# Index gathers and scatters from GpSimd for the second half of x and of the result

### What is the reference?

```python
x = x + tanh(g_xattn) * cross_attention(layernorm(x), ctx, Wq, Wk, Wv, Wo, bo)
xn = layernorm(x)
vals, idx = top_k(xn @ router_w.T, 2)
g = sigmoid(vals); g = g / (g.sum() + 1e-10)
for e in range(8):
    ge = sum(g where idx == e)
    y += ge * ((silu(xn @ w_gate[e]) * (xn @ w_up[e])) @ w_down[e])
out = x + tanh(g_ffn) * y
```

### What does the change do?

The second half of `x` is read by four gathers, one for each of the four row groups. A gather takes 128 row numbers from one column of `row_of`, which GpSimd fills with an iota, and brings one row of 512 bytes to each partition. The gathers stand ahead of all other work of GpSimd. The plain load on ScalarE's queue is gone. The second half of the result is written by four scatters with the same row numbers, issued by GpSimd after its last sum; the plain stores on the queues of SyncE and ScalarE are gone. Waits on the second half now count four transfers.

```diff
+        row_of = sb("row_of", [P, T], U32)
 ...
             sp.dma_start(out_rows[:, 0], y[:, 0]).then_inc(out_stored[0], 16)
-            sp.wait_ge(y_made, 2)
-            sp.dma_start(out_rows[:, 1, 0:2], y[:, 1, 0:2]).then_inc(out_stored[1], 16)
             sp.wait_ge(out_stored[0], 16)
-            sp.wait_ge(out_stored[1], 32)
+            sp.wait_ge(out_stored[1], 16 * T)
 
         @block.gpsimd
         def _(pool):
+            nc.gpsimd.iota(row_of[:], pattern=[[1, T]], base=S, channel_multiplier=T).then_inc(rows_made, 1)
+            pool.wait_ge(rows_made, 1)
+            for t in range(T):
+                nc.gpsimd.indirect_dma_start(
+                    out=x_sb[:, 1, t], out_offset=None, in_=x_flat,
+                    in_offset=bass.IndirectOffsetOnAxis(ap=row_of[:, t:t + 1], axis=0)).then_inc(in_x[1], 16)
             nc.gpsimd.memset(ident[:], 0.0).then_inc(zeroed, 1)
 ...
-                pool.wait_ge(in_x[b], 16)
+                pool.wait_ge(in_x[b], 16 if b == 0 else 16 * T)
 ...
             add_pair(Q - 3)
 
+            for t in range(T):
+                pool.wait_ge(y_made, 2 + t // 2)
+                nc.gpsimd.indirect_dma_start(
+                    out=out_flat, out_offset=bass.IndirectOffsetOnAxis(ap=row_of[:, t:t + 1], axis=0),
+                    in_=y[:, 1, t], in_offset=None).then_inc(out_stored[1], 16)
+            pool.wait_ge(out_stored[1], 16 * T)
+
         @block.scalar
 ...
             act.dma_start(x_sb[:, 0], x_rows[:, 0]).then_inc(in_x[0], 16)
-            act.dma_start(x_sb[:, 1], x_rows[:, 1]).then_inc(in_x[1], 16)
 ...
-            act.wait_ge(y_made, 3)
-            act.dma_start(out_rows[:, 1, 2:T], y[:, 1, 2:T]).then_inc(out_stored[1], 16)
-            act.wait_ge(out_stored[1], 32)
```

More of the change, by code:

```diff
@@ L73, in gated_cross_attention_and_top2_experts @@
     out_rows = out.rearrange("b (p t) d -> p b t d", t=T)
+    x_flat = x.rearrange("b s d -> (b s) d")
+    out_flat = out.rearrange("b s d -> (b s) d")
     ctx_rows = ctx.rearrange("b m d -> (b m) d")
@@ L172, in gated_cross_attention_and_top2_experts @@
         out_stored = [sem(f"out_stored{b}") for b in range(B)]
-        zeroed, blank_made = sem("zeroed"), sem("blank_made")
+        zeroed, blank_made, rows_made = sem("zeroed"), sem("blank_made"), sem("rows_made")
         ident_made, center_made = sem("ident_made"), sem("center_made")
@@ L555, in statistics @@
             def statistics(b):
-                dve.wait_ge(in_x[b], 16)
+                dve.wait_ge(in_x[b], 16 if b == 0 else 16 * T)
                 for t in range(T):
@@ L879, in turn_tokens @@
             def turn_tokens(b):
-                pe.wait_ge(in_x[b], 16)
+                pe.wait_ge(in_x[b], 16 if b == 0 else 16 * T)
                 for t in range(T):
```

### What did one profiled run look like?

How to read it: one execution, slowest core, us unless ns; L and a number is a source line. 1 busy time by engine, 2 the same in 40 slices (tenths; PEclk the granted TensorE clock), 3 DMA queues, 4 the chain that set the end, 5 groups by cost and what they waited for, 6 DMA issues and landing times.

```text
span 118.9 us, 1894 instructions
## 1 busy us (share of the span) xinstructions
PE 106.4 (90%) x509; PEld 80.8 (68%) x509; DVE 92.9 (78%) x206; ACT 57.8 (49%) x110; POOL 54.6 (46%) x55
## 2 busy tenths in 40 slices
PE   6964999992899999998299999999999999999990
PEld 2454779830698768774277887877877787787880
DVE  0342499999888898799979966878868878789972
ACT  2103459350767442942364657576466674556300
POOL 6230524919035700296424719594719694621400
PEclk9999599999999999999959999999999999999999
DMA  3758100330300000000014069354143212200022
GB/s 104 251 137 285 52 0 0 92 90 3 88 0 0 0 0 6 3 0 0 0 39 143 6 192 257 114 177 146 50 133 88 54 34 88 83 5 0 0 85 97
DMA packets 8456, 8.63 MB, mean 73 GB/s; under 512 B 1064, under 2 KB 6128, under 8 KB 8448
## 3 DMA queue, kind: packets, MB, share of 16 engines
q1 hardware_dynamic: 7872, 7.61, 21.3%
q10 hardware_dynamic: 576, 0.92, 2.4%
HBM read 7.97 MB, written 0.56 MB: 72 GB/s over the span
## 4 chain that ended last, share of the span: by engine, by line
PE 52%; DVE 20%; issue 8%; DMA 6%; ACT 6%; POOL 4%; SPq 1%; DVEq 0%; POOLq 0%; ACTq 0%
PE bank L1012 28%; PE bank L1049 16%; DMA g_raw<-in_g_ffn_dram 6%; DVE hid L730 2%; DVE xn L653 2%; DVE hid_lo L734 2%; PE bank L1097 2%; PE bank L926 2%; ACT expd L451 2%; POOL top_exp L362 1%; POOL rstd L356 1%; DVE top_exp L694 1%; DVE gate_sum L700 1%; DVE row_max L602 1%; DVE row_sum L612 1%
## 5 line engine op out<-in xcount | busy, mean ns | idle before, releaser
L734 DVE TENSOR_TENSOR hid_lo<-hid,hid_hi 128x512 fp32r<-128x512 f32 x32 | 27.1, 849 | 2.1 <-ACT hid_hi L501 1.6
L730 DVE TENSOR_TENSOR hid<-bank,silu_g 128x512 f32<-128x512 f32 x32 | 22.0, 686 | 8.1 <-PE bank L1012 7.0
L1012 PE MATMUL bank<-xn2T_hi,gu_hi 128*128 128x512 f32 x64 | 26.0, 406 | 2.5 <-DVE hid L730 2.1
L495 ACT ACTIVATE silu_g<-bank 128x512 f32<-128x512 f32 x32 | 19.0, 594 | 17.6 <-PE bank L1012 17.6
L371 POOL TENSOR_TENSOR acc<-acc,weighted 128x512 f32<-128x512 f32 x14 | 19.0, 1360 | 18.1 <-DVE weighted L746 18.1
L501 ACT ACTIVATE hid_hi<-hid 128x512 fp32r<-128x512 f32 x32 | 20.0, 626 | 15.0 <-DVE hid L730 14.8
L1012 PE MATMUL bank<-xn2T_hi,gu_lo 128*128 128x512 f32 x64 | 25.6, 400 | 0.0
L1012 PE MATMUL bank<-xn2T_lo,gu_hi 128*128 128x512 f32 x64 | 25.2, 399 | 0.0
L333 POOL TENSOR_TENSOR gu_lo<-raw_gu,gu_hi 128x512 fp32r<-128x512 f32 x8 | 12.1, 1509 | 12.4 <-ACT gu_hi L436 12.4
L1012 PEld LDWEIGHTS bank<-xn2T_hi,gu_hi 128*128 128x128 f32 x64 | 12.0, 188 | 5.8 <-POOL gu_lo L333 2.5
L1049 PE MATMUL bank<-hid_hi,d_hi 128*128 128x512 f32 x32 | 14.1, 440 | 0.7 <-DVE hid_lo L734 0.6
(11 more groups left out here) (108 smaller groups left out, 143.7 us busy)
## 6 DMA issues: line engine op xcount, KB each, us to landing
gate_row<-gates_dram SPq DMA_DIRECT2D x12, 256.0 KB, 3.3
raw_gu<-in_L_ffn_w_gate_dram SPq DMA_DIRECT2D x8, 128.0 KB, 2.2
raw_gu<-in_L_ffn_w_up_dram SPq DMA_DIRECT2D x8, 128.0 KB, 2.7
raw_d<-in_L_ffn_w_down_dram SPq DMA_DIRECT2D x8, 128.0 KB, 3.6
x_sb<-in_x_dram ACTq DMA_DIRECT2D x2, 256.0 KB, 4.5
wk_sb<-in_L_xattn_Wk_dram ACTq DMA_DIRECT2D x1, 256.0 KB, 2.8
wq_sb<-in_L_xattn_Wq_dram SPq DMA_DIRECT2D x1, 256.0 KB, 4.8
wv_sb<-in_L_xattn_Wv_dram SPq DMA_DIRECT2D x1, 256.0 KB, 7.7
```

What stands on the lines that cost most here:

```text
L495: nc.scalar.activation(silu_g[:, n % 2], gate_bank[n % 2][:], ACT.Silu).then_inc(silu_done, 1)
L730: nc.vector.tensor_tensor(hid[:, n % 2], up_bank[n % 2][:], silu_g[:, n % 2], ALU.mult).then_inc(hid_done, 1)
L734: nc.vector.tensor_tensor(hid_lo[:, n % 4], hid[:, n % 2], hid_hi[:, n % 4].bitcast(F32), ALU.subtract).then_inc(hid_lo_done, 1)
L1012: mm = nc.tensor.matmul(dest[i][0][:], w[:, k, i, cols], xt[:, half], start=start, stop=stop)
```

### How fast was the old version?

| what | us |
|---|---|
| time, median of two runs | 119.81 |
| the two runs | 119.25, 120.36 |
| span of the profiled execution | 118.9 |
| TensorE busy | 106.4 (90%) |
| VectorE busy | 92.9 (78%) |
| ScalarE busy | 57.8 (49%) |
| GpSimd busy | 54.6 (46%) |

### Did it help?

The kernel now needs 6.7% more time.

The change makes the kernel slower: 127.97 us, median of two runs (127.53 and 128.42), against 119.81 us; the estimated ratio is 1.067, 95% interval 1.056 to 1.078. In the sets of runs further down, executions more than 1.5% above the fastest of the same kernel are left out of the medians and the ratios. The profiled execution after took 128.42 us with a span of 126.5 us, 7.6 us longer than the span before (118.9).

What follows compares the result with a forecast made beforehand. Bounds: the stores after the last result and the loads before the first matrix products, with TensorE 90% busy in between. Sum: 119.8 + 4.3 (end) + 0.5 (start) = 124.6 us, range 122.2 to 128.2.

Steps and rivals of the forecast that it cites:

- The forecast of the end: Stores after the last result: four scatters in a row, 1.2 us each, the last landing near 122.8, 4.3 us later.
- the two rows that were to bound it: Price of one scatter's issue on GpSimd: between a plain issue of 0.36 us and a GpSimd instruction of one microsecond.
- The forecast of the start: Loads before the first matrix products: identity ready near 6.5 us, TensorE's chain shifts 2 us, mostly swallowed; 0.5 us added.
- a slow first gather: At the start: it would break through the slack and add 2 to 3 us; no chance of its own given.
- The arrival of the gathered data: At the start: gathers issued by 6 us should land by 9, before the second half's first transpose at 11.70.

### Why the time came out above the forecast but inside its range

The main cause is the row of four index scatters on GpSimd at the end. With the scatters put in and the load left plain the kernel took 126.1 us where the unchanged kernel beside it took 118.74 (estimated ratio 1.060, interval 1.048 to 1.072), and in the traces of the full change 4.94 of the 7.6 us by which the span grew come after the start of the last pieces of the result. One scatter starts every 1.27 us (0.96 us of work and 0.30 us of issue), and the last starts 3.9 us after the first, although all results were ready 0.2 us after the first had started. Replacing two of the four by one plain store shortened the way from the first result to the end of the span from 8.1 to 5.3 us. Of the 3.4 us by which the time exceeds the forecast of 124.6, some 0.6 came at the end and 2.2 before it; the other 0.6 us are the difference between the growth of the time (8.2) and of the span (7.6), which is within the spread of executions.

**The forecast of the end: the mechanism and nearly the size.** It held that four scatters of 1.2 us stand in a row and that the last lands 1.8 us after it is done, 4.3 us later than the plain stores. Measured were 1.27 us each and a landing 2.3 us from the start of the last issue. The 1.2 us was an estimate above the two rows that were to bound it (0.36 and 1.03 us), so that its closeness is partly luck; and two smaller misses worked against each other, as the first scatter started 0.28 us behind its result and the last landed 1.35 us, not 1.8, after GpSimd was done with it. From the first piece of the result to the last landing the plain stores took 0.47 us until the second was issued and 1.8 us to land, 2.3 us; the scatters took 0.28 until the first started, 3.91 until the last started and 2.3 to land, 6.5 us: 4.2 us more. Behind the last landing the span went on for 0.4 us before and 1.1 us after the change (0.6 us with two scatters), which the forecast did not have; what fills these the traces do not show. So the end cost 4.94 us in the span.

**The forecast of the start: too small.** It held that a wait of TensorE at the start would be swallowed by a later idle time of 2.06 us, and added 0.5 us. The measured loss is 1.86 us at the first row maximum and 2.66 us at the last pieces of the result. The wait itself was foreseen (the identity came at 7.2 us, forecast 6.5), and its slack was real. What the sum lacked is the clock: TensorE idled 2.93 us for the identity, then its granted clock was 0.50 (1.2 of 2.4 GHz) until about 14.2 us, and the two projections took 1.81 + 2.02 us in place of 1.04 + 1.13. With the gathers alone the first row maximum started at 15.31 us; with the gathers in the same place and seven more warming products, so that TensorE had only 0.20 us of wait before the same late identity, the clock stayed at 1.00 and it started at 13.72 us, where a kernel with the plain load, also at full clock, had it at 13.71. So the lower clock, not the wait, made the loss at the start; against an undisturbed start it is 15.31 - 13.71 = 1.6 us with the gathers alone and 16.62 - 13.71 = 2.9 us in the profiled execution of the full change, where the spell lasted to 14.2 us and not to 11.3. The unchanged kernel's profile had a spell of its own there, from 11.7 to 15.1 us, so that the difference shown is only 1.86; profiled again it had one too, and its first row maximum at 14.13 us. The forecast also named a start that loses 2 to 3 us, by a slow first gather: that size came, but not by that cause, as the first gather kept GpSimd 1.12 us against 0.95 for the others. Idle time does not always bring the lower level: with the scatters alone TensorE idled 2.05 us for a load until 10.49 us and kept 1.00. The Trainium skill, "TensorE: Matmul & The Clock Gate", section "What's actually happening", says that the throttled clock is the default and that activity releases it; the two kernels with gathers in front agree: granted 0.50 after the idle time, 1.00 with warming in its place.

**The arrival of the gathered data: wrong, but hidden.** The forecast had it by 9 us; in the kernel with more warming products VectorE waited for it until 11.65 us. With the late identity this cost nothing, since that half was first transposed at 14.54 us. With the gathers moved behind the identity it became the limit: the context was transposed at 4.53 us again, but the data landed at 12.57 us, TensorE idled 2.27 us and fell to the lower clock there, and the first row maximum started at 15.46 us, no better than with the gathers in front.

**A part that was not in the sum.** 0.83 us more came between 33 and 46 us, where the granted clock was 0.57 from 31 to 35 us. Kernels without any gather had such a spell too (the one with the scatters alone at 30 to 34 us, the unchanged kernel, profiled again, at 29 to 35), so this part is not tied to the change; where a spell falls differs between executions. In the unchanged kernel's two profiles the same stretch took 12.0 us without such a spell and 14.2 us with it; after the change it took 12.8.

**What stays open.** Whether gathers beside a busy TensorE cost nothing in time: with them the first row maximum and the last pieces of the result start at 13.72 and 116.08 us, with the plain load and the scatters alone at 13.71 and 116.15, but that kernel took 121.2 us against 118.74 of the unchanged one (estimated ratio 1.024, interval 1.007 to 1.041), and executions of one kernel differ by about 2 us.

### What carries over to other kernels?

Index DMAs are work for GpSimd, about 1.27 us for each set of 128 rows here, one after the other: at the end of a kernel each of them is on the path, where a plain store is a third of a microsecond of issue and two queues share it. Work put ahead of a constant that TensorE waits for can be charged twice: once as a wait, which may have slack, and again as half clock after it, which here outran the slack; filling the wait with warming products brought the first row maximum forward by 1.59 us. Moving such gathers later only helps if their data, here about 6 us from issue, still comes in time.

### What did the runs show of the hardware that was not expected?

- The first index DMA of an execution starts late: 0.69 us behind the iota with the gathers first, 0.48 us with them behind the identity, 0.91 us behind its result with the scatters alone; a scatter that followed gathers started 0.28 us behind its result, later ones of a row 0.30 us after one another.
- Four gathers issued from 1.68 to 6.55 us beside the loads of the start took 5.6 us to land (median, 5.3 to 6.2), scatters of the same size at the end of the kernel 2.3 us (2.3 to 2.4).
- The plain load and the gathers moved the same bytes, but with the gathers the gate scalar that ScalarE waits for came at 8.93 us, not 9.96 (8.38 to 8.93 in the four kernels with gathers, 9.37 to 9.96 in the four profiles with plain loads).
